# A graph layer on one core: transfers, tiles and key turns of the first stage put in another order

## What was changed

In `prepare` the load of the edges, the payload store and the clear become one transfer each, on POOL's queue; the table stores move from POOL to SyncE, among the x loads. The order of early loads, the times of the reciprocals, of the squares and the root, and of the tiles change; all 50 tiles precede the last key turn. In `sum_edges` the first gather precedes the third fetch. In `finish` VectorE, ScalarE, SyncE and POOL do the same first work in another order; 16 small weight transfers move to POOL, and the fifth softplus block moves into the loop of chunks.

```diff
-PIECES, CLEARS = 16, 8
-FIRST_PIECE, FIRST_STORE = 6, 26
...
-        FINISH_AT = (4, 13, 26, 38, 51, 64, 75, 85, 92, 103)
-        TILES_AT = (16, 16, 20, 22, 25, 27, 30, 33, 36, 39, 41, 45, 47, 49, 49)
+        FINISH_AT = (5, 16, 29, 37, 50, 64, 74, 85, 95, 105)
+        TILES_AT = (16, 17, 21, 21, 25, 27, 30, 32, 35, 38, 41, 43, 46, 49, 50)
...
-                if stage == 6:
+                if stage == 5:
                     squares()
...
         def _(sp):                                  # prepare
             sp.dma_start(src[:, :], a["src"]).then_inc(s_src, 16)
+            for i in range(5):
+                load(i)
             sp.dma_start(rvec[:, :, :], a["edge_attr_3"]).then_inc(s_edge, 16)
...
-            for i in range(RING):
-                load(i)
-                if i >= FIRST_PIECE:
-                    load_piece(i - FIRST_PIECE)
+            for i in range(5, RING):
+                load(i)
...
-            for i in range(RING, NT):
-                normed.wait(sp, i - RING)
-                load(i)
-                if i < FIRST_PIECE + PIECES:
-                    load_piece(i - FIRST_PIECE)
-                if i == FIRST_STORE:
-                    sp.wait_ge(s_unit, 3)
-                if FIRST_STORE <= i < FIRST_STORE + PIECES:
-                    store_piece(i - FIRST_STORE)
-            sp.wait_ge(s_pay_out, 16 * PIECES)
-            for n in range(CLEARS):
-                sp.dma_start(sums[:, some, :], zeros...).then_inc(s_cleared, 16)
+            behind = RING + 2
+            for i in range(RING, NT + behind):
+                if i < NT:
+                    normed.wait(sp, i - RING)
+                    load(i)
+                if i >= behind:
+                    store(i - behind)                # waits for drained, then table <- table_rows
...
         def _(pool):                                # prepare
+            pool.dma_start(pay[:, :, :], a["edges"]).then_inc(s_pay, 16)
             pool.memset(zeros[:, :], 0.0).then_inc(s_zeros, 1)
-            for i in range(NT):
-                drained.wait(pool, i)
-                pool.dma_start(a["table"][i * P:(i + 1) * P, :], table_rows[i % ROWS][:, :]).then_inc(s_tab[i % ROWS], 16)
+            pool.wait_ge(s_unit, 3)
+            pool.dma_start(a["pay"].rearrange("(p j) r -> p j r", p=C), pay[:, :, :]).then_inc(s_pay_out, 16)
+            pool.wait_ge(s_pay_out, 16)
+            pool.wait_ge(s_zeros, 1)
+            pool.dma_start(node_sums, zeros...).then_inc(s_cleared, 16)
...
-            act.wait_ge(s_edge, 32)                 # prepare: before the tiles
-            for n in range(3): Square rvec -> rsq
-            act.wait_ge(s_w_in, 32); w_in = w_in_raw * RC
+                if n == 3: the squares; if n == 5: w_in    # in the loop of tiles
-                if n == 20:
+                if n == 13:
                     act.wait_ge(s_rsq, 1)
                     nc.scalar.activation(rnorm[:, :], rsq[0], ACT.Sqrt).then_inc(s_rnorm, 1)
...
+                if at < made == NT:                 # PE: the last tile before the last key turn
+                    project(NT - 1)
...
                 fetch(g0.later(1))                  # sum_edges, POOL
+                gather(g0)
                 fetch(g0.later(2))
-                gather(g0)
                 gather(g0.later(1))
...
-            for s in range(4):                      # finish, SP: 2 chunks of x, first, blocks, 2 chunks of x
+            for s in range(2):
                 sp.dma_start(x[:, s, :, :], rows_of[s]).then_inc(s_x[s], 16)
...
+                for dst, src in weights:            # finish, POOL: 16 columns and biases
+                    pool.dma_start(dst, src).then_inc(s_w_few, 16)
...
+            sizes(0); sizes(1)                      # finish, DVE: the new order
+            memsets
+            add_logs(0); sizes(2); add_rows(c0)
+            add_logs(1); sizes(3); split_first(); decode(c0)
+            add_logs(2); add_rows(c1); add_logs(3)
+            # the fifth block: sizes(4) and add_logs(4) in the bodies of chunks 16 and 17
```

More of the change, by code:

```diff
@@ L49 @@
 BATCH = 5
-PIECES, CLEARS = 16, 8
-FIRST_PIECE, FIRST_STORE = 6, 26
-assert TILES % PIECES == 0
 FREE = 1024
@@ L343, in place_units @@
             def place_units():
-                dve.wait_ge(s_pay, 16 * PIECES)
+                dve.wait_ge(s_pay, 16)
                 for i in range(3):
@@ L470, in _, with load, store @@
             sp.dma_start(src[:, :], a["src"]).then_inc(s_src, 16)
+            def load(i):
+                sp.dma_start(x_t[i % RING][:, :], a["x"][i * P:(i + 1) * P, :]).then_inc(s_x[i % RING], 16)
+            def store(i):
+                drained.wait(sp, i)
+                sp.dma_start(a["table"][i * P:(i + 1) * P, :], table_rows[i % ROWS][:, :]).then_inc(s_tab[i % ROWS], 16)
+            for i in range(5):
+                load(i)
             sp.dma_start(rvec[:, :, :], a["edge_attr_3"]).then_inc(s_edge, 16)
@@ L495, in _ @@
                 sp.dma_start(keep["wf1"][ROW * t + NRBF:ROW * t + NRBF + 1, t, :], a["bf1"]).then_inc(s_wf1, 16)
-            for i in range(RING, NT):
-                normed.wait(sp, i - RING)
-                load(i)
-                if i < FIRST_PIECE + PIECES:
-                    load_piece(i - FIRST_PIECE)
-                if i == FIRST_STORE:
-                    sp.wait_ge(s_unit, 3)
-                if FIRST_STORE <= i < FIRST_STORE + PIECES:
-                    store_piece(i - FIRST_STORE)
-            sp.wait_ge(s_pay_out, 16 * PIECES)
-            sp.wait_ge(s_zeros, 1)
-            sums = keep["node_sums"][:, :, :].rearrange("p b n -> p (b n)").rearrange("p (a z) -> p a z", z=ZERO)
-            for n in range(CLEARS):
-                some = slice(n * (4 * NP // ZERO // CLEARS), (n + 1) * (4 * NP // ZERO // CLEARS))
-                sp.dma_start(sums[:, some, :], zeros[:, :].unsqueeze(1).to_broadcast([C, 4 * NP // ZERO // CLEARS, ZERO])).then_inc(s_cleared, 16)
+            behind = RING + 2
[5 more added lines that the diff above has]
+                    store(i - behind)
             sp.wait_ge(s_wf1, 16 * 2 * TPG)
-            sp.wait_ge(s_cleared, 16 * CLEARS)
+            for s in range(ROWS):
+                sp.wait_ge(s_tab[s], 16 * (NT // ROWS + (s < NT % ROWS)))
         @block.gpsimd
@@ L522, in _ @@
                                pattern=[[-1, C]], channel_multiplier=1).then_inc(s_id, 1)
+            pool.dma_start(pay[:, :, :], a["edges"]).then_inc(s_pay, 16)
             pool.memset(zeros[:, :], 0.0).then_inc(s_zeros, 1)
-            for i in range(NT):
-                drained.wait(pool, i)
-                pool.dma_start(a["table"][i * P:(i + 1) * P, :], table_rows[i % ROWS][:, :]).then_inc(s_tab[i % ROWS], 16)
-            for s in range(ROWS):
-                pool.wait_ge(s_tab[s], 16 * (NT // ROWS + (s < NT % ROWS)))
+            pool.wait_ge(s_unit, 3)
+            pool.dma_start(a["pay"].rearrange("(p j) r -> p j r", p=C), pay[:, :, :]).then_inc(s_pay_out, 16)
+            pool.wait_ge(s_pay_out, 16)
+            pool.wait_ge(s_zeros, 1)
+            pool.dma_start(keep["node_sums"][:, :, :].rearrange("p b n -> p (b n)").rearrange("p (a z) -> p a z", z=ZERO),
+                           zeros[:, :].unsqueeze(1).to_broadcast([C, 4 * NP // ZERO, ZERO])).then_inc(s_cleared, 16)
+            pool.wait_ge(s_cleared, 16)
         @block.scalar
@@ L540, in _ @@
             order = (0, 2 * C, 1, 2 * C + 1)
-            act.wait_ge(s_edge, 32)
-            for n in range(3):
-                nc.scalar.activation(rsq[n], rvec[:, n, :], ACT.Square).then_inc(s_sq, 1)
             act.wait_ge(s_bias_raw, 16)
@@ L546, in _ @@
                 nc.scalar.copy(keep["bias"][:, n, :], bias_raw[:, first:first + 2 * C - 1:2]).then_inc(s_bias, 1)
-            act.wait_ge(s_w_in, 32)
-            nc.scalar.mul(w_in[:, :, :], w_in_raw[:, :, :], RC).then_inc(s_w_in, 1)
             act.wait_ge(s_const, 3)
@@ L597, in _ @@
                         root_of(n // BATCH)
-                if n == 20:
+                if n == 3:
+                    act.wait_ge(s_edge, 32)
+                    for m in range(3):
+                        nc.scalar.activation(rsq[m], rvec[:, m, :], ACT.Square).then_inc(s_sq, 1)
+                if n == 5:
+                    act.wait_ge(s_w_in, 32)
+                    nc.scalar.mul(w_in[:, :, :], w_in_raw[:, :, :], RC).then_inc(s_w_in, 1)
+                if n == 13:
                     act.wait_ge(s_rsq, 1)
@@ L662, in _ @@
                              start=True, stop=True).then_inc(s_base, 1)
[L663 to L666, removed]
 def sum_edges(nc, a, keep):
@@ L1044 @@
 NF = 9
-N_FIRST, N_WEIGHTS = 20, 24
+N_FIRST, N_BLOCKS, N_FEW = 20, 8, 16
 PARTS = 3
@@ L1103, in finish @@
         s_w = sem("f_w")
+        s_w_few = sem("f_w_few")
         s_parts = sem("f_parts")
@@ L1140, in finish, with soft_at @@
         OUTS = 6
+        EARLY = 4
+        def soft_at(ch, later=0):
+            n = (ch.it - later + 4) // 5
```

(127 more changed lines are left out.)

## The computation

```python
x = x + gnn(layernorm(x), src, dst, edge_attr_20, edge_weight, edge_attr_3, ...)
x = x + ffn(layernorm(x), Wa, ba, Ws, bs)

def gnn(x, idx_i, idx_j, f_ij, rcut_ij, r_ij, ...):
    xs = x[:, :C] @ (W_in2f_s / sqrt(C))           # the node table: 512 values a node
    xv = einsum('nci,cf->nfi', x[:, C:], W_in2f_v) / sqrt(C)
    sj, vj = xs[idx_j], xv[idx_j]                  # gathered for each edge
    u = r_ij / norm(r_ij)                          # unit vectors
    W = ((softplus(f_ij @ Wf1 + bf1) - LOG2) @ Wf2 + bf2) * rcut_ij
    agg = segment_sum(messages(sj, vj, u, W), idx_i)
    S = (softplus(agg_s @ W1_s) - LOG2) @ W2_s     # and V = agg_v @ W1_v @ W2_v

def ffn(x, Wa, ba, Ws, bs):                        # 3 layers of width 160, two sets of weights
    y = where(m_add, pipeline(features(x), Wa, ba), where(m_sub, pipeline(features(x), Ws, bs), ...))
    return x + one-hot digits of y, where a row is active
```

## The kernel as it stood

| us | VectorE | ScalarE | TensorE | DMA share | GB/s |
|---|---|---|---|---|---|
| 0 to 50 | 24.21 | 24.71 | 1.07 | 0.67 | 215 |
| 50 to 100 | 33.27 | 32.52 | 28.03 | 0.80 | 256 |
| 100 to 150 | 42.50 | 23.69 | 20.38 | 0.35 | 118 |
| 150 to 200 | 35.09 | 35.29 | 31.31 | 0.75 | 275 |
| 200 to 250 | 34.45 | 38.34 | 30.12 | 0.58 | 191 |
| 250 to 300 | 43.55 | 19.47 | 30.18 | 0.85 | 286 |
| 350 to 400 | 39.88 | 29.22 | 49.68 | 0.37 | 100 |
| 2450 to 2500 | 38.14 | 11.15 | 33.82 | 0.17 | 44 |
| 2500 to 2550 | 37.26 | 16.84 | 50.00 | 0.27 | 86 |

### Profiler output for the unedited kernel

One profiled execution on the slowest core, in us unless ns is written; L12 is line 12 of the kernel. 1 busy time (PEld: TensorE's weight loads), 2 busy tenths in 40 slices (PEclk: granted clock), 3 DMA queues, 4 the chain that ended last, 5 costly groups with the idle time before them and its releaser, 6 DMA issues. The chain is left out here.

```text
span 2785.0 us, 54596 instructions
## 1 busy us (share of the span) xinstructions
PE 2524.0 (91%) x15779; PEld 2002.7 (72%) x15779; DVE 2111.2 (76%) x6600; ACT 1462.1 (53%) x3191; POOL 1586.9 (57%) x1629
## 2 busy tenths in 40 slices
PE   1466499999999999999999999999999999869998
PEld 1455278778778788777777777877877878746665
DVE  6677478777777778787778787877777777777775
ACT  5566255555555555555555555555555555433332
POOL 0011477777777777777777777777777777300000
PEclk9867699999999999999999999999999999979998
DMA  7577333343433333333334343334343433222221
GB/s 225 161 271 243 116 102 107 101 109 99 111 100 108 101 108 105 103 104 104 105 103 108 100 110 98 108 100 111 97 111 98 111 100 108 68 63 84 84 83 57
DMA packets 123197, 312.34 MB, mean 112 GB/s; under 512 B 29499, under 2 KB 43260, under 8 KB 123016
## 3 DMA queue, kind: packets, MB, share of 16 engines
q0 software_dynamic: 91808, 231.27, 30.5%
q1 hardware_dynamic: 30472, 79.53, 8.6%
q10 hardware_dynamic: 864, 0.92, 0.1%
HBM read 260.25 MB, written 38.45 MB: 107 GB/s over the span
## 5 line engine op out<-in xcount | busy, mean ns | idle before, releaser
L873 PEld LDWEIGHTS ps_sum<-hot,msg 128*128 128x128 f32 x7840 | 1061.1, 192 | 375.3 <-issue 346.4
L873 PE MATMUL ps_sum<-hot,msg 128*128 128x44 f32 (+1 forms) x7840 | 1123.1, 283 | 0.9 <-DVE msg L983 0.9
L734 POOL DMA_INDIRECT epay<-pay,ids x784 | 786.8, 1004 | 303.3 <-issue 187.4
L744 POOL DMA_INDIRECT got<-table,epay x784 | 770.3, 983 | 238.9 <-issue 236.1
L859 PE MATMUL ps_w<-wf,hT 128*128 128x512 f32 x1568 | 832.3, 613 | 0.0
L966 DVE SCALAR_TENSOR_TENSOR dot<-got,epay,dot 128x128 f32<-128x128 f32 x1568 | 449.6, 347 | 427.5 <-ACT dot L791 420.6
L798 ACT COPY ps_w<-bias 128x512 f32<-128x512 f32 x784 | 463.0, 591 | 287.5 <-DVE msg L983 274.3
L791 ACT ACTIVATE dot<-got,epay 128x128 f32<-128x128 f32 x784 | 250.4, 390 | 472.9 <-DMA got<-table,epay 429.1
L983 DVE TENSOR_TENSOR msg<-ps_w,got 128x384 f32<-128x384 f32 x784 | 425.3, 542 | 0.0
L981 DVE TENSOR_TENSOR msg<-ps_w,got 128x256 f32<-128x256 f32 x784 | 323.1, 412 | 6.7 <-PE ps_w L859 5.9
L859 PEld LDWEIGHTS ps_w<-wf,hT 128*128 128x128 f32 x1568 | 250.0, 194 | 7.8 <-issue 1.3
(11 more groups left out here) (176 smaller groups left out, 2545.5 us busy)
## 6 DMA issues: line engine op xcount, KB each, us to landing
node_sums<-zeros SPq DMA_DIRECT2D x8, 1573.5 KB, 25.6
node_sums<-in_edges SPq DMA_DIRECT2D x16, 784.0 KB, 9.4
pay<-node_sums SPq DMA_DIRECT2D x16, 784.0 KB, 8.3
epay<-pay,ids POOLq DMA_INDIRECT x784, 2.3
got<-table,epay POOLq DMA_INDIRECT x784, 3.6
x_t<-in_x SPq DMA_DIRECT2D x50, 250.0 KB
table<-table_rows POOLq DMA_DIRECT2D x50, 250.0 KB, 6.6
x<-in_x SPq DMA_DIRECT2D x25, 500.0 KB
```

Of the source, the lines that this page charges most:

```text
L734: pool.indirect_dma_start(pay[gr.slot][:, t, :], None, a["pay"], bass.IndirectOffsetOnAxis(ap=ids4[gr.slot][:, t:t + 1], axis=0)).then_inc ...
L744: pool.indirect_dma_start(got[gr.slot][:, t, :, :].rearrange("p b c -> p (b c)"), None, a["table"], bass.IndirectOffsetOnAxis(ap=pay[gr.sl ...
L873: last = nc.tensor.matmul(acc[:, cols, :].rearrange("p b w -> p (b w)"), m[:, b, :], hots.rearrange("p b w -> p (b w)"), start=(t == 0 and ...
```

## On the chip

The kernel now needs 1.1% more time.

The changed kernel takes 2828.38 us (2823.15 to 2830.1), where the kernel before takes 2795.49 us: 1.0107 times as long, with a 95% interval of 1.0075 to 1.0139. The two profiled executions have spans of 2826.5 and 2785.0 us; that of the kernel before, at 2786.84 us, lies 8.7 us under its median. The second stage starts at 350.59 instead of 309.65 us, 40.9 us later. The time is lost in the first stage.

A forecast was written before the change was run, and what follows sets the result against it. In the first stage VectorE's sort was taken as the long chain, with the transfers as the limit once its waits shrank. Savings of 30 + 4 + 9 = 43 us from 2795.5 gave 2752 us, range 2728 to 2786.

The forecast's parts named there:

- 30 us less in the first stage: First stage: 33 us of VectorE's waits and most of 8 us behind the sort, held to 30 us by transfers, not 41.
- 4 in the sum stage's start: Sum stage: the first gather, which the first products wait for, moves ahead of four fetches of about 1.25 us: 4 us.
- 9 in the node stage's: Node stage start: four softplus blocks no longer precede the first row sums, and 16 weight columns leave SyncE's queue: 9 us.
- the transfers then become the limit: First stage: payload and clear, DMA 0.85 busy at 286 GB/s, can only start earlier; this holds the gain to 30 us.
- a gain of 25 to 30 us: First stage: payload and clear start earlier by as much as the unit vectors come earlier, about 25 to 30 us.
- the waits that were to halve: First stage, VectorE: 37.4 us for `std`, 17.8 for key turns, 16.2 for `rnorm`; about half of 71 us goes, 33 us.
- The rival that I named: First stage: single transfers, 100 KB a partition, crowd out x's 2 KB rows; stage ends near 335 us, kernel 2808; slower 0.07.
- the tail behind the sort: End of first stage: with all 50 tiles made before the last key turn, most of 8 us before the next matmul goes.

## Looking back

### Why the prediction was wrong

**The forecast.** I predicted 2752 us: 30 us less in the first stage, 4 in the sum stage's start, 9 in the node stage's. The measured time is 2828.38 us. In the profiles the first stage is 40.9 us longer instead of 30 us shorter, which is most of the 76 us by which I missed.

**The main cause: table stores on SyncE's queue, whose 125-row transfers keep to five DMA engines. Moved there alone, they cost 41.6 us in the kernel before.** In the changed kernel, x loads and table stores both go out from SyncE. Where nothing else runs, from 250 to 300 us, the share of the 16 engines is 0.33 (five are 0.31) at 125 GB/s, and in the packet records from 90 to 130 us SyncE's queue has five packets in flight for 76% of the time, at 121 GB/s. I read this as five full engines beside eleven idle ones. The Trainium skill (DMA: Bandwidth & Descriptors, Why a DMA increments its semaphore by 16 and not by 1) says that a transfer issued from SyncE runs on the largest number of engines up to 16 that divides the outer size of both its sides. That is 5 for the 125 rows of a tile, and the trace agrees.

The packet records bear the width out. Beside the data they hold packets of 4 bytes: from 240 to 345 us of the changed kernel 208 of them for 41.6 tiles' worth of bytes, five a transfer; in the kernel before 800 for the 50 table stores from POOL, 16 each; with the tile transfers cut into 112 and 13 rows, 29 a tile. And over the whole first stage, four to six packets are in flight for 74 us of the kernel before, 195 us of the changed kernel, 175 us with the table stores alone moved, and 9 us with the tile transfers cut.

What the five engines must carry can be estimated. The three bulk transfers (edge load, payload store and clear) are 38.6 MB, of which 5/16 is 12.1 MB; the x tiles are 12.8 MB. Table stores add another 12.8 MB from SyncE, but about 4.0 MB where they come from POOL and spread over all engines. That is 37.7 MB against 28.9 MB, or 311 against 238 us at 121 GB/s, in a stage that took 310 us before; by this estimate 311 us is the least that the stage can take, with the five never idle. The paces fit: with payload pieces beside them, tiles were 4.7 us apart in the kernel before (587 KB on the five engines, 124 GB/s) and 6.0 us with the table stores moved (763 KB, 127 GB/s). I count what falls on the five engines: an x tile is 256 KB, a table store 256 KB from SyncE or 80 from POOL, and a payload piece 251 of its 803.

Two runs show it. With the table stores alone moved to SyncE (and the clears issued between the last of them) the time was 2839.03 us, 41.6 us more than the 2797.46 us of the kernel before beside it. Of this, 33.5 us had come by the end of the sort. It is not that x loads merely stood behind table stores that waited for their tile: from 150 to 220 us fewer than four packets were in flight for only 0.7% of the time, so data was always on the way. With the tile transfers of the changed kernel cut into 112 and 13 rows, nothing else touched, it fell from 2828.38 to 2796.83 us; this cut also widens the x loads, which keep to five engines in the kernel before too.

**The second cause: payload and clear asked for all at once while tiles still need x.** SyncE's x loads and one table store in the changed kernel, start and duration in us:

```profile
116.27 0.26 SPq L470 DMA_DIRECT2D x_t<-in_x  x1
...
133.49 0.26 SPq L470 DMA_DIRECT2D x_t<-in_x  x1
...
152.15 0.26 SPq L470 DMA_DIRECT2D x_t<-in_x  x1
153.09 20.15 SPq L474 DMA_DIRECT2D table<-table_rows  x1
184.01 0.26 SPq L470 DMA_DIRECT2D x_t<-in_x  x1
...
213.06 0.26 SPq L470 DMA_DIRECT2D x_t<-in_x  x1
...
225.84 0.26 SPq L470 DMA_DIRECT2D x_t<-in_x  x1
...
245.04 0.26 SPq L470 DMA_DIRECT2D x_t<-in_x  x1
...
266.03 0.26 SPq L470 DMA_DIRECT2D x_t<-in_x  x1
```

Four tiles take 17.2 us before the payload (116.27 to 133.49). Then one table store is issued over 20.15 us, and between the loads at 152.15 and 184.01 us lie 31.9 us. During the clear two neighbours are 12.8 us apart (213.06 and 225.84), and from 245.04 us on five tiles take 21.0 us again. TensorE's key turns stand behind tiles in its order, so VectorE waits 28.5 and 23.9 us for them. Given out piece by piece with the tiles, payload and clear cost 21 us less (2807.2 us). It is not the size of the packets: the same pieces back to back took 2833.33 us. Nor is it the edge load: put back in pieces, with all else as changed, it left the time at 2830.06 us.

**All of the loss is in the transfers.** With all of them put back and the rest of the change kept, the kernel took 2770.23 us, 58 us less than the changed kernel; with them alone changed in the kernel before, 2854.73 us. How the 58 us divide is not shown exactly: the changed kernel with only its table stores back on POOL's queue was not run, and the 41.6 and 21 us above were measured in different kernels.

**The step that failed.** I said that with the waits gone "the transfers then become the limit", and read that limit from a DMA share of 0.85 at 286 GB/s, as one pool. I took an earlier start of payload and clear to be a gain of 25 to 30 us. The pool is not one: in these runs the queue that a transfer is issued from, and its number of rows, decide how many engines carry it. I did not price the table stores' move to SyncE at all. The unit vectors came no earlier either: the payload started at 143.89 us, 141.59 before. In the changed kernel 45.0 us of waiting for the first `std`, from the edge load on, took the place of the waits that went. With the edges in pieces that wait was 16.0 us and the payload still started at 144.67 us, as tiles then came 5.6 to 7.2 us apart; with the tile transfers cut it started at 136.49 us.

The gain was priced too high as well. Even with all transfers put back, the payload's first piece started at 132.51 us, 9.1 us earlier and not 25 to 30, and the stage was 17.8 us shorter, not 30. Of the waits that were to halve, only that for `rnorm` went: those for `std` and turns came to 62.1 us, 61.2 before.

**The rival that I named** (bulk transfers crowd the rows of x out, 2808 us) had the right stalls, but blamed the 100 KB rows. Its price was too low, and I gave it too small a chance. The share of 0.33 was hard to see before the change, because table stores spread over all engines there; but tiles 4.7 us apart at a share of 0.76 and 278 GB/s (150 to 210 us in the kernel before) was, looking back, a sign that x was not waiting for all 16.

**What was right.** With all tiles made before the last key turn, the tail behind the sort shrank by 8.0 us, from 9.28 to 1.28 us. The wait for `rnorm`, 16.2 us, went. In the node stage the first layer came 12.1 us sooner after the stage's first load, and the stage took 345.8 to 347.6 us in the six profiles with the node stage's new order, against 352.4, 358.9 and 359.0 us in three with the old: 5 to 13 us, where I said 9.

**What was wrong besides.** The first gather of the sum stage moved ahead, and the first products came 4.8 us sooner; but those of the next two groups came no sooner (30.6 and 40.5 us after the stage's first matmul, 30.4 and 40.6 before), as POOL issues the same fetches and gathers up to there. The sum stage took 2128.3 to 2130.3 us in six profiles with the new order, and 2123.0, 2127.3 and 2129.4 us in three with the old. The 4 us were not there.

### What to carry to other kernels

Before moving a transfer to another queue, ask how many DMA engines it will run on there. A share near 5/16 at a steady pace, with an engine waiting for data, meant here that five engines were full; cutting 125 rows into 112 and 13 gave back 31.6 us. A large transfer that nobody needs yet was best given out piece by piece, in step with the work that needs its own data now.

### What the runs showed of the hardware

- A transfer's width depended on its row count and its issuing queue: SyncE's 125-row tiles moved at 121 to 125 GB/s with the DMA 0.33 busy; cut into 112 and 13 rows, the share was 0.50 at 150 GB/s, and there ScalarE set the pace of the tiles, 3.3 us (busy 31.90 of 34 us).
- SyncE's own issue was held up while a large transfer ran: five x loads took it 37.28 us during the edge load, where the next six, after it, took 14.84 us, and one table store during the payload took 20.15 us.
- Beside the payload store in packets of 50,176 bytes (146 to 180 us) SyncE's queue moved 10.5 GB/s; beside the same store in packets of 6,272 bytes (150 to 185 us of the run with pieces back to back) it moved 34.4 GB/s.
- One transfer of 12.8 MB from POOL, the edge load, landed in 38.7 us, and the payload store in 36.9 us; the clear, of nearly the same size but in rows of 4.2 KB, took 57.2 us beside the tiles.
- Why the sum stage is 4 us shorter in the profile of the kernel before than in any other was not tried.
